# Softmax denominators through two 32x32 transposes: the normalisation of attention windows on VectorE

### What does this kernel compute?

```python
h = layernorm(x)                                   # x: 16 x 2048 x 1024, float32
q, k, v = split(h @ w_qkv + b_qkv)                 # 16 heads of 64
q, v = q + 2 * (q @ a_q) @ b_q, v + 2 * (v @ a_v) @ b_v
attn = softmax(q @ k.T * 64 ** -0.5, axis=-1)      # per head, 2048 x 2048
x = x + (attn @ v) @ w_proj + b_proj
h = layernorm(x)
x = x + bitlinear(silu(bitlinear(h, w_gate)) * bitlinear(h, w_up), w_down)
# bitlinear: int8-like activations per row, ternary weights; w_gate and w_up 4096 x 1024
```

### Which lines change?

In bank 6 the same denominator stands in all partitions of a head. The first transpose of 32x32 blocks, in place of the copy, puts 32 different denominators down the partitions, each repeated along the 32 columns of its block; the reciprocal reads one column of each block, 16 in all. The second transpose reads these columns with a stride of zero, 32 times each, and so spreads them back over partitions into the other half of `dsb`. The halves of `dsb` no longer alternate between windows, so the waits change. The second eviction of the output projection (`pj_evict` of `n + 2`) moves from between the two reciprocals to behind the multiply.

```diff
-                    if w >= 2:
-                        e.wait_ge(*at("onm", s, w - 2))
-                    mark(e.tensor_copy(dsb[:, w % 2, :], PS[:, 6, :]), "dcp", s, w)
-
-            def norm_rec(w, h):
+                    if w >= 1:
+                        e.wait_ge(*at("spr", s, w - 1))
+                    mark(e.transpose(dsb[:, 0, :], PS[:, 6, :]), "dcp", s, w)
+
+            def norm_rec(w):
                 if w >= 0:
-                    x = dsb[:, w % 2, h * 256:(h + 1) * 256]
+                    x = dsb[:, 0, 0:512:32]
                     e.wait_ge(*at("dcp", s, w))
-                    mark(e.reciprocal(x, x), "rec", s, w, h)
+                    mark(e.reciprocal(x, x), "rec", s, w)
+
+            def norm_spread(w):
+                if w >= 0:
+                    e.wait_ge(*at("rec", s, w))
+                    if w >= 1:
+                        e.wait_ge(*at("onm", s, w - 1))
+                    mark(e.transpose(dsb[:, 1, :].rearrange("p (a b) -> p a b", b=32),
+                                     dsb[:, 0, 0:512:32].unsqueeze(2).broadcast_to([128, 16, 32])), "spr", s, w)
 
             def norm_out(w):
                 if w >= 0:
                     j, qw = divmod(w, 4)
-                    e.wait_ge(*at("rec", s, w, 1))
+                    e.wait_ge(*at("spr", s, w))
                     mark(e.tensor_tensor(o_fm[:, j, qw * 512:(qw + 1) * 512], PS[:, 4 + w % 2, :],
-                                         dsb[:, w % 2, :], ALU.mult), "onm", s, w)
+                                         dsb[:, 1, :], ALU.mult), "onm", s, w)
...
                         norm_den(w - 1)
-                        norm_rec(w - 1, 0)
+                        norm_rec(w - 1)
+                        norm_spread(w - 1)
+                        norm_out(w - 1)
                         if pj_of(n + 2):
                             pj_evict(s, e, *pj_of(n + 2), 7)
-                        norm_rec(w - 1, 1)
-                        norm_out(w - 1)
...
             norm_den(NWIN - 1)
-            norm_rec(NWIN - 1, 0)
-            norm_rec(NWIN - 1, 1)
+            norm_rec(NWIN - 1)
+            norm_spread(NWIN - 1)
             norm_out(NWIN - 1)
```

More of the change, by code:

```diff
@@ L199, in build_once @@
         setup lodp fmm fold stat rstd xn tr xcp vmm vev qkm qke
-        sc ex den dcp rec onm wred wsum wmean wtn
+        sc ex den dcp rec spr onm wred wsum wmean wtn
         pj bpa pres st2 rs2 xn2 qc xq xi xtr xt gsc
```

### Where does the old version spend its time?

The page is one execution under the profiler, slowest core; times in us unless marked ns, Lnnn a source line. Parts: engine busy times, 40 slices in busy tenths (PEclk is TensorE's granted clock), DMA queues, the critical chain, the costliest instruction groups (busy, mean ns, idle before and its releaser), DMA issues.

```text
span 2901.6 us, 46273 instructions; the slowest of 8 cores (2888.3 to 2901.6 us)
## 1 busy us (share of the span) xinstructions
PE 2776.6 (96%) x15957; PEld 1144.4 (39%) x15957; DVE 1638.1 (56%) x2431; ACT 1545.1 (53%) x1793; POOL 170.8 (6%) x178
## 2 busy tenths in 40 slices
PE   5999999999899999999999999999989999999998
PEld 2333323223344444444443333333334444444443
DVE  5677777786687728346453333333376583662641
ACT  2488888886454415224322888888853252431330
POOL 0000001003102000000000000000130100000000
PEclk9999999999999999999999999999999999999999
DMA  8487765555564332342560000000263324232323
GB/s 190 142 247 234 232 204 183 167 182 147 187 204 156 117 109 95 138 95 80 167 196 8 8 8 8 8 9 1 68 173 95 124 81 146 81 118 91 102 92 113
DMA packets 97661, 348.84 MB, mean 120 GB/s; under 512 B 10144, under 2 KB 14240, under 8 KB 82848
## 3 DMA queue, kind: packets, MB, share of 16 engines
q1 hardware_dynamic: 74944, 282.44, 30.5%
q0 software_dynamic: 22496, 63.45, 7.9%
HBM read 308.10 MB, written 50.33 MB: 124 GB/s over the span
## 4 chain that ended last, share of the span: by engine, by line
PE 81%; DVE 7%; issue 5%; DMA 4%; ACT 2%; POOL 0%; DVEq 0%; SPq 0%; ACTq 0%; POOLq 0%
PE ps_all L1165 28%; PE ps_all L1288 15%; PE ps_all L1104 9%; PE ps_all L1082 8%; PE ps_all L1018 8%; PE ps_all L1087 6%; PE ps_all L1011 3%; PE ps_all L1226 2%; PE ps_all L1262 2%; DVE dsb L729 2%; DMA wv<-w_v 1%; DMA s_x<-xr 1%; DMA xr<-x 1%; DVE wst L756 1%; ACT exps L537 1%
## 5 line engine op out<-in xcount | busy, mean ns | idle before, releaser
L537 ACT ACTIVATE exps<-ps_all 128x1024 bf16<-128x1024 f32 x1024 | 1004.4, 1021 | 287.1 <-PE ps_all L1104 281.5
L1165 PE MATMUL ps_all<-gus,xi_fm 128*128 128x512 fp8e4 x4096 | 920.1, 379 | 10.6 <-DVE hbuf L824 10.6
L556 ACT ACTIVATE silu<-ps_all,col 128x512 f32<-128x512 f32 x256 | 175.9, 687 | 762.6 <-PE ps_all L1165 762.3
L1165 PEld LDWEIGHTS ps_all<-gus,xi_fm 128*128 128x128 bf16 x4096 | 391.7, 98 | 452.9 <-issue 18.0
L1288 PE MATMUL ps_all<-ds,hi_fm 128*128 128x512 fp8e4 x2048 | 452.0, 380 | 2.5 <-DVE hi_fm L979 2.5
L1104 PE MATMUL ps_all<-qk 64*128 64x512 bf16 x2048 | 400.5, 388 | 8.7 <-ACT exps L537 5.2
L1082 PE MATMUL ps_all<-exps,v_tm 128*64 128x512 bf16 x2048 | 405.4, 393 | 0.0
L1087 PE MATMUL ps_all<-exps,oneb 128*64 128x512 bf16 x2048 | 393.0, 380 | 0.0
L1018 PE MATMUL ps_all<-xn_fm,wqk 128*128 128x512 bf16 x1024 | 296.3, 384 | 15.4 <-DVE qk L668 15.4
L1288 PEld LDWEIGHTS ps_all<-ds,hi_fm 128*128 128x128 bf16 x2048 | 198.2, 98 | 233.9 <-issue 5.8
L1104 PEld LDWEIGHTS ps_all<-qk 64*128 64x128 bf16 x2048 | 99.2, 93 | 426.4 <-issue 424.6
(11 more groups left out here) (97 smaller groups left out, 1662.2 us busy)
## 6 DMA issues: line engine op xcount, KB each, us to landing
wst<-w_ffn SPq DMA_DIRECT2D x83, 1024.0 KB, 7.1
gus<-s_g SPq DMA_DIRECT2D x64, 512.0 KB, 3.8
gus<-s_u SPq DMA_DIRECT2D x64, 512.0 KB, 4.8
ds<-s_d SPq DMA_DIRECT2D x128, 256.0 KB, 2.8
xs<-x SPq DMA_DIRECT2D x32, 512.0 KB, 5.3
xr<-x SPq DMA_DIRECT2D x32, 512.0 KB, 4.6
s_x<-xr POOLq DMA_DIRECT2D x32, 512.0 KB, 4.8
rl<-s_x SPq DMA_DIRECT2D x32, 512.0 KB, 4.5
```

The source lines that it names most:

```text
L537: mark(e.activation(exps[:, n % 4, :, :], PS[:, 2 * (n % 2):2 * (n % 2) + 2, :], AF.Exp, scale=ASCALE), "ex", s, n)
L1165: m = e.matmul(PS[:, 2 * (n % 2) + u, :], xi_fm[:, g % 2, cc, k * 128:(k + 1) * 128], gus[:, fw % 2, u, cc * 512:(cc + 1) * 512], start=cc ...
```

### How fast was the old version?

| what | value |
|---|---|
| measured time, median of 3 | 2899.53 us |
| profiled execution, slowest core | span 2901.6 us |
| TensorE busy | 2776.6 us (96%) |
| VectorE busy | 1638.1 us (56%) |
| ScalarE busy | 1545.1 us (53%) |
| L729 reciprocal, 128x256, x128 | 215.8 us, 1725 ns each |
| L723 copy of the denominators, 300 to 1000 us | 691 ns each |
| 120 to 293 us (first sequence): TensorE, VectorE, ScalarE busy | 162.91, 134.18, 146.83 of 173 us |
| 1600 to 2100 us (second sequence): TensorE, VectorE, ScalarE busy | 497.08, 177.19, 444.52 of 500 us |
| granted TensorE clock of that core | 0.994 |

### What happened to the run time?

The edit saved 0.95% of the run time.

The changed kernel takes 2871.59 us (median of 5 runs), against 2899.53 us: 28 us less. The ratio is 0.9905, 95% interval 0.9889 to 0.9922.

A forecast was written before the change was run, and what follows sets the result against it. TensorE, busy 96% of the span, was taken to set the time. Terms of 22 to 25, 3 to 5 and 1 to 2 us summed to 26 to 32 us, less some loss at DMA: 2873 us, range 2863 to 2886.

The forecast's parts named there:

- cheaper normalisation buys almost nothing in the windows of the second sequence: Second sequence's windows: TensorE is busy 497 of 500 us and VectorE has room, so almost no gain.
- about 19 of 24 waits go: First sequence, TensorE's waits for q/k evictions: about 19 of 24, those behind a normalisation, go whole, 22 to 25 us.
- The chain: VectorE's normalisation ahead of the q/k eviction: falls from about 4.9 to 2.3 us, with each transpose at 0.69 us.
- The output projection: Last windows of both sequences: of 13.9 us of waits and the rest, 3 to 5 us gained, net of the moved eviction.
- the loss at the end of the first sequence: Where the first sequence's end hangs on DMA: some of the gain is lost again, no size given.
- The start of the feed-forward part: Start of the feed-forward part: 1 to 2 us gained.
- The way to the other side: Normalisation: float32 transposes take about 2 us or more each, giving about 2902 us; chance of slower by over 0.2%: 0.03.

### Why was the prediction right, and which of its terms were off?

The forecast was 2873 us, from a sum of terms that gave 26 to 32 us of gain; the kernel takes 2871.59 us, against 2899.53 us before, 28 us less. Where medians are given below, they are over the eight cores of one profiled execution of each kernel.

**The main cause.** TensorE sets the time, and in the first sequence it waited for VectorE's eviction of the q/k projection at step 8 of a window, because copy, reciprocals, multiply and a piece of weight work stood in front of it. The change shortens that chain by 2.2 us, and the waits at these evictions fall from 30.4 us in 24 waits to 8.9 us in 8. When a reciprocal of 2.54 us on a scratch tile was put behind the multiply, in windows of the first sequence, with the transposes kept, the waits came back to 33.8 us and the kernel was back within 0.2% of the time before (ratio 0.9983). When only seven weight reductions of the kernel before were moved behind the eviction, seven waits and 7 us went away without any change to the normalisation. These two runs show the cause from both sides.

**That cheaper normalisation buys almost nothing in the windows of the second sequence was right.** The second sequence's attention shortens by 2.5 us, the first's by 24.6 (630.3 to 605.7). With the change in the first sequence alone the ratio was 0.9918, against 0.9905 with both, and the first sequence's attention was nearly as short as with the whole change (606.9 us). The median span of the cores fell from 2895.6 to 2868.7 us with the first sequence alone and to 2863.6 with both, so the second sequence brings about 5 of 32 us, part of it behind its windows.

**That about 19 of 24 waits go, worth 22 to 25 us, was right in kind, and the count was one too high.** On the core that was slowest before, 18 of the 24 waits stand at step 8 behind a normalisation, 13 in windows with a weight reduction and 5 in windows with ternary passes, 21.5 us in all; after the change none of these is left. The forecast counted 14 windows with a reduction, but the first window has no normalisation ahead of it. The fall from 24 to 8 hides this, as it compares two cores, and two short waits of 0.40 and 0.30 us are new on the second of them; by medians the waits fell from 25 to 7, and by 23 us. Of the eight that are left seven are at step 0 of a window, as forecast, with no normalisation between the weight units and the eviction. In the trace after, one window has its ternary passes run without a gap from 398.00 us until the eviction at 406.86 us, with the transposes long done.

**The chain was forecast to fall from 4.9 to 2.3 us, and fell to 2.75.** The transposes took 0.72 and 0.71 us where 0.69 was taken from the copy, the small reciprocal 0.26 where 0.2 was taken. The rest, 0.37 us, is the time between instructions that wait for each other, which the forecast put at nothing. It did no harm, since 1.07 us more, put behind the multiply, cost nothing that shows in the time either.

**The output projection was sized right.** 3 to 5 us were forecast. By medians its waits for VectorE fell from 12.5 to 8.8 us, 3.8 us less. On the slowest cores alone it was 13.9 to 11.6, and this small sum differs among the cores by more than that: after the change it lies between 7.9 and 12.1 us. The one long wait in it stayed and grew, from 5.6 to 6.5 us by medians. VectorE itself is idle ahead of this eviction (7.81 us on core 4 before), waiting for GpSimd's addition of the bias, and GpSimd for the input rows that come by DMA (12.09 us). So the change could not shorten it; this is the loss at the end of the first sequence that the forecast named without a price.

**The start of the feed-forward part was undersized.** 1 to 2 us were forecast; TensorE's waits for the gated product (`hbuf`) fell from 8.6 to 5.0 us by medians, from 10.6 to 5.9 on the slowest cores. The last window's normalisation stands ahead of the first of these products on VectorE. In the second sequence, on core 4, the wait was 3.8 us before and 0.3 us after. With the change in the first sequence alone these waits stayed in the second: 2.3 us before, 2.2 with the first sequence alone, 0.6 with both, by medians (for the output projection 4.2, 3.5 and 1.2 us). The sum varies among cores and runs by about 2 us, so it is the least certain.

**That the forecast came within 2 us of the time is in part luck.** By medians the waits named here fell by 23 + 3.8 + 3.6, some 30 us, near the middle of the forecast's sum, and the time fell by 28 (the median span of these executions by 32). The 2873 us stood at the low end of that sum, for a loss without a price, and the undersized last term pulled the other way.

**The way to the other side** was a float32 transpose at 2 us or more, with a stride of zero above all. It took 711 ns, like the one from PSUM (717 ns).

### What carries over to other kernels?

When an engine is off the critical path on average, look for the instruction of it that the bounding engine waits for, and count what stands ahead of it in program order: there, and only there, its time is worth something, up to the length of the wait. The gain has a threshold: here 151 us of VectorE's work were removed for 28 us, and 30 us of it could be given back at no cost that shows, while 71 us, given back in the same places, took about 23 us of the gain away. Before making an operation cheaper, try to move a piece of unrelated work behind the instruction that is waited for; seven such moves brought a quarter of this gain for one edited number. Count such waits by window on one core, before and after: two sums from two cores can hide what went and what is new.

### What did the runs show of the hardware?

- A 32x32 block transpose of 128x512 float32 took 717 ns from PSUM and 711 ns from SBUF with a source stride of zero, against 691 ns for the copy from PSUM. The spread over the partitions of a 32-row block thus costs about what a copy does. The Trainium skill, Vector Engine (DVE) Microarchitecture Reference, section 3.8, says that the transpose is pipelined at one element per cycle and lane; that the time stays at the copy's agrees with it.
- The reciprocal is paid by the column: 256 ns for 16 columns, 1067 for 148, 1725 for 256, 2543 for 384. From the first and the third that is (1725 - 256) / 240 = 6.1 ns a column, 4.5 times the copy's 691 / 512 = 1.35, in which the copy's fixed part is included. The Trainium skill, VectorE: DVE Perf Modes, section "First, the fixed hardware budget", calls the reciprocal an iterative division in hardware with a repeat count of 8. No run here shows the iterations; what the runs show is the price per column.
- In this chain an instruction that needs the result of the one before it on VectorE starts about 0.1 us behind its end, and 0.17 us behind the short reciprocal, so the four instructions lose 0.10 + 0.17 + 0.10 = 0.37 us between them.
